# Feed-forward gate and up products as three rounded products of high and low parts

**Profiler page.** The page is one execution under the profiler, slowest core; times in us unless marked ns, Lnnn a source line. Parts: engine busy times, 40 slices in busy tenths (PEclk is TensorE's granted clock), DMA queues, the critical chain, the costliest instruction groups (busy, mean ns, idle before and its releaser), DMA issues.

```text
span 3984.3 us, 166527 instructions
## 1 busy us (share of the span) xinstructions
PE 3702.1 (93%) x68864; PEld 2421.5 (61%) x68864; DVE 2896.7 (73%) x4240; ACT 2819.8 (71%) x4583; POOL 2597.3 (65%) x1946
## 2 busy tenths in 40 slices
PE   6998968999999999999999999999999999999997
PEld 2444425666666666666666666666666666666664
DVE  5666636777777777777778778777677777777875
ACT  3666646777777777777777777777677777777774
POOL 3212117777787777777777877777767777767672
PEclk7999978999999999999999999999999999999998
DMA  0000015555555555555555555555555555555553
GB/s 31 2 3 3 3 46 172 168 162 152 165 169 157 166 155 158 156 163 168 155 162 154 169 159 166 158 157 171 150 165 157 159 156 172 161 156 169 155 153 102
DMA packets 371436, 548.41 MB, mean 138 GB/s; under 512 B 57697, under 2 KB 268257, under 8 KB 370273
## 3 DMA queue, kind: packets, MB, share of 16 engines
q1 hardware_dynamic: 370272, 537.37, 47.1%
q10 hardware_dynamic: 384, 0.00, 0.0%
HBM read 21.50 MB, written 4.19 MB: 6 GB/s over the span
## 4 chain that ended last, share of the span: by engine, by line
PE 52%; DVE 10%; ACT 7%; issue 5%; DMA 5%; SPq 4%; POOL 2%; DVEq 0%; POOLq 0%; ACTq 0%
PE s_psum L1399 7%; PE ov_psum L1429 5%; PE ow_psum L1452 5%; PE ov_psum L1378 5%; PE t_psum L1440 4%; DVE qk_t L1594 3%; PE qk_psum L1491 3%; PE t_psum L1411 3%; SPq L998 3%; PE qk_psum L1502 3%; PE qk_psum L1343 2%; PE qk_psum L1345 2%; PE qk_psum L1344 2%; PE s_psum L1481 2%; DMA swapped<-xn 2%
## 5 line engine op out<-in xcount | busy, mean ns | idle before, releaser
L1117 POOL TENSOR_TENSOR swapped<-swapped,rope 128x512 f32<-128x512 f32 x768 | 1129.4, 1491 | 833.0 <-DMA swapped<-xn 822.7
L1594 DVE SCALAR_TENSOR_TENSOR qk_t<-norms,z 128x1024 f32<-128x1024 f32 x384 | 600.1, 1563 | 15.7 <-DMA norms<-rnx 10.9
L1213 ACT ACTIVATE v_in<-t_psum 128x512 f32<-128x512 f32 x384 | 229.0, 596 | 457.9 <-PE t_psum L1367 457.2
L1125 POOL TENSOR_TENSOR z<-z,swapped 128x512 f32<-128x512 f32 x384 | 547.3, 1425 | 0.0
L1123 POOL TENSOR_TENSOR z<-z,swapped 128x512 f32<-128x512 f32 x384 | 543.9, 1416 | 0.0
L1601 DVE TENSOR_REDUCE mx<-s_psum 128x8 f32<-128x512 f32 x384 | 265.7, 692 | 369.5 <-PE s_psum L1399 369.5
L1579 DVE TENSOR_TENSOR z<-qk_psum,rope 128x1024 f32<-128x1024 f32 x384 | 466.4, 1215 | 2.6 <-ACT xn L1178 2.3
L1429 PEld LDWEIGHTS ov_psum<-v_sh,pT 64*32 64x32 f32 x12288 | 323.8, 106 | 195.9 <-issue 195.7
L1178 ACT ACTIVATE xn<-qk_psum 128x1024 f32<-128x1024 f32 x384 | 392.0, 1021 | 67.3 <-PE qk_psum L1345 62.7
L1183 ACT ACTIVATE ln_std<-xn 128x1024 f32<-128x1024 f32 x384 | 407.3, 1061 | 12.2
L1429 PE MATMUL ov_psum<-v_sh,pT 64*32 64x65 f32 x12288 | 382.3, 220 | 35.1 <-DMA v_sh<-v_in 15.5
(11 more groups left out here) (158 smaller groups left out, 8158.6 us busy)
## 6 DMA issues: line engine op xcount, KB each, us to landing
swapped<-xn SPq DMA_DIRECT2D x768, 256.0 KB
norms<-rnx SPq DMA_DIRECT2D x1536, 128.0 KB
v_sh<-v_in SPq DMA_DIRECT2D x384, 195.0 KB, 3.0
v_sh<-v_in SPq DMA_DIRECT2D x288, 65.0 KB, 3.5
stage<-in_w_qkv SPq DMA_DIRECT2D x68, 128.0 KB
ln_x<-xres SPq DMA_DIRECT2D x48, 128.0 KB
ln_x<-xres SPq DMA_DIRECT2D x48, 127.8 KB
w_o<-in_w_o SPq DMA_DIRECT2D x12, 256.0 KB, 3.1
```

Source lines behind the costliest of these rows:

```text
L1117: pool.tensor_tensor(x, x, rope[:, q, 1, :], ALU.mult).then_inc(other_ready, 1)
L1125: pool.tensor_tensor(z[:, k, 1, :], z[:, k, 1, :], swapped[:, k, 1, :], ALU.add).then_inc(z_ready, 1)
L1594: dve.scalar_tensor_tensor(qk_t[:, k, :, WIN:WIN + S], rnb[:, k, :, :], RN_CLAMP, z[:, k, :, :], ALU.max, ALU.mult).then_inc(qk_ready, 1)
```

**Old kernel.**

| what | before |
|---|---|
| median of 3 runs | 4001.16 us (3990.89 to 4007.61) |
| profiled execution | 3986.07 us |
| its span | 3984.3 us |
| TensorE matmul busy | 3702.1 us (93%) |
| VectorE busy | 2896.7 us (73%) |
| ScalarE busy | 2819.8 us (71%) |
| GpSimd busy | 2597.3 us (65%) |
| mean granted TensorE clock | 0.971 |

**Reference program.**

```python
x = x + attention(layernorm(x))            # x: 8 batches x 512 rows x 128, causal, 16 heads of 8
y = x
for i in range(6):                         # 16 heads of 64, windows of 32
    y = local_attention(shift(y) @ Wqkv[i], q_scale[i], k_scale[i]) @ Wo[i] + y
    h = layernorm(shift(y)) * g[i] + b[i]  # 512 x 128 for each batch
    a, gate = split(h @ W1[i] + b1[i])     # 128 -> 2 x 341
    y = (a * gelu(gate)) @ W2[i] + b2[i] + y
return x + y                               # float32 throughout
```

**Patch.** The normalised rows are written by ScalarE twice, once in float32 and once rounded to F32R (`f_high`), and GpSimd subtracts the two into `f_low` at the start of its slot of step 5. GpSimd also splits the weights `w_1` once a layer into a high and a low part, from a staging place that the DMA fills in two pieces. Each gate and up product becomes three F32R products summed in PSUM: high x high, high x low rows, low x high rows. To make room, the exponentials are written over their inputs, and `pr`, `pT` and `root_sq` share other tiles.

```diff
@@ -749,11 +749,15 @@
         CHUNK = 256
         part = ExitStack()
         stage = sb(part, "stage", [128, 2, CHUNK])
-        norms = sb(part, "norms", [128, 4 * S + 3 * 256])
+        norms = sb(part, "norms", [128, 4 * S + 2 * 256])
         w_hi = sb(part, "w_hi", [128, 3 * INNER], F32R)
         w_lo = sb(part, "w_lo", [128, 3 * INNER], F32R)
         w_o = sb(part, "w_o", [128, INNER // 128, D])
-        w_1 = sb(part, "w_1", [128, 2 * FF])
+        w_1 = sb(part, "w_1", [128, 2 * FF], F32R)
+        w1_low = sb(part, "w1_low", [128, 2 * FF], F32R)
+        w1_stage = sb(part, "w1_stage", [128, 2 * FF - S])
+        f_high = sb(part, "f_high", [128, S], F32R)
+        f_low = sb(part, "f_low", [128, S], F32R)
         w_2 = sb(part, "w_2", [128, 3, D])
         vec = sb(part, "vec", [128, NVEC])
         scale_col = sb(part, "scale_col", [128, 4])
@@ -767,9 +771,9 @@
         head_ones = sb(part, "head_ones", [128, WIN])
         band = sb(part, "band", [128, 256], BF16)
         rnx = sb(part, "rnx", [128, 2, 256])
-        pr = sb(part, "pr", [128, HALF, 2 * WIN])
-        pe_ = sb(part, "pe_", [128, HALF, 2 * WIN])
-        pT = sb(part, "pT", [128, 4, 128])
+        pr = ln_sq[:, 1, :].rearrange("p (h d) -> p h d", h=HALF)
+        pe_ = pr
+        pT = xn[:, 7, :].rearrange("p (i t) -> p i t", i=4)
         o_t = sb(part, "o_t", [128, 2, 4, WD])
         oT = sb(part, "oT", [128, 2, 4, 128])
         v_in = sb(part, "v_in", [128, 2, T, HALF, WD + 1])
@@ -781,10 +785,12 @@
         raw = xn[:, 0:4, :].rearrange("p (k q) t -> p k q t", k=2)
         sq = ln_std[:, :, :]
         rnb = norms[:, 0:4 * S].rearrange("p (k q t) -> p k q t", k=2, q=2)
-        log_ss, root, root_sq = (norms[:, 4 * S + 256 * i:4 * S + 256 * i + 256] for i in range(3))
+        log_ss, root = (norms[:, 4 * S + 256 * i:4 * S + 256 * i + 256] for i in range(2))
+        root_sq = log_ss
+        W1_PARTS = ((0, S, flat(stage[:, :, :])), (S, 2 * FF, w1_stage[:, :]))
         f_x, f_root = (ln_x[:, i, :] for i in range(2))
         f_c, f_v = (ln_c[:, i, :] for i in range(2))
-        f_sq, f_xn = (ln_sq[:, i, :] for i in range(2))
+        f_sq = ln_sq[:, 0, :]
         gel = xn[:, 4:7, :]
         tables_n = swapped[:, 0, :, :].rearrange("p q t -> p (q t)").rearrange("p (j f d) -> p j f d", j=T, f=4)
         tables_d = z[:, :, :, :].rearrange("p k q t -> p (k q) t")
@@ -807,6 +813,10 @@
         scale_in = sem("scale_in")
         gain_in = sem("gain_in")
         w1_in = sem("w1_in")
+        w1_hi_ready = sem("w1_hi_ready")
+        w1_ready = sem("w1_ready")
+        fx_ready = sem("fx_ready")
+        flow_ready = sem("flow_ready")
         w2_in = sem("w2_in")
         part_ready = sem("part_ready")
         w_hi_ready = sem("w_hi_ready")
@@ -879,7 +889,7 @@
         CHUNKS = (0, INNER, V_AT, V_AT + 256, 256, INNER + 256, V_AT + 512, V_AT + 768,
                   512, INNER + 512, 768, INNER + 768)
         NC = len(CHUNKS)
-        first_stage = [(pe_, pr)[i // 2][:, 4 * (i % 2):4 * (i % 2) + 4, :].rearrange("p h d -> p (h d)") for i in range(4)]
+        first_stage = [flat((pr, pT)[i // 2][:, :, :])[:, CHUNK * (i % 2):CHUNK * (i % 2) + CHUNK] for i in range(4)]
 
         @dataclass(frozen=True)
         class Span:
@@ -1034,7 +1044,8 @@
                         if s == 16:
                             since(sp, hid_ready, l * B * 3)
                             alone(sp)
-                            sp.dma_start(w_1[:, :], w1[l, :, :]).then_inc(w1_in, 16)
+                            for lo, hi, home in W1_PARTS:
+                                sp.dma_start(home, w1[l, :, lo:hi]).then_inc(w1_in, 16)
                         if s == 17:
                             since(sp, ffn_done, l * B)
                             alone(sp)
@@ -1136,6 +1147,22 @@
                     pool.wait_ge(xs_parts_ready, (l * B + b) * 2 + 2)
                     alone(pool)
 
+                def split_w1(l):
+                    pool.wait_ge(w1_in, l * 32 + 32)
+                    alone(pool)
+                    for lo, hi, home in W1_PARTS:
+                        pool.tensor_copy(w_1[:, lo:hi], home).then_inc(w1_hi_ready, 1)
+                    pool.wait_ge(w1_hi_ready, l * 2 + 2)
+                    alone(pool)
+                    for lo, hi, home in W1_PARTS:
+                        pool.tensor_tensor(w1_low[:, lo:hi], home, w_1[:, lo:hi], ALU.subtract).then_inc(w1_ready, 1)
+
+                def low_rows(f):
+                    pool.wait_ge(fx_ready, f + 1)
+                    pool.wait_ge(xn_ready, f + 1)
+                    alone(pool)
+                    pool.tensor_tensor(f_low[:, :], f_root, f_high[:, :], ALU.subtract).then_inc(flow_ready, 1)
+
                 def normalise_rows(f):
                     pool.wait_ge(fr_ready, f + 1)
                     pool.wait_ge(fsq_ready, f + 1)
@@ -1151,6 +1178,11 @@
                         sine_tables(l)
                         if span is HEAD:
                             split_chunk(l, 5)
+                    b = span.batch(s, 5)
+                    if b is not None:
+                        if s < U and b % B == 0 and span.live(0):
+                            split_w1(l)
+                        low_rows(l * B + b)
                     if s % PAIRS == 3 and span.live(s) and span.live(s + 5):
                         low_part(l, s // PAIRS + 1)
                     if span.live(s):
@@ -1239,7 +1271,8 @@
                     act.wait_ge(fn_ready, f + 1)
                     act.wait_ge(gain_in, (layer_of(l, b) + 1) * 16)
                     alone(act)
-                    act.activation(f_xn, f_c, ACT.Identity, bias=vec[:, 1:2], scale=vec[:, 0:1]).then_inc(xn_ready, 1)
+                    act.activation(f_root, f_c, ACT.Identity, bias=vec[:, 1:2], scale=vec[:, 0:1]).then_inc(fx_ready, 1)
+                    act.activation(f_high[:, :], f_c, ACT.Identity, bias=vec[:, 1:2], scale=vec[:, 0:1]).then_inc(xn_ready, 1)
 
                 def keep_gate(l, b, c):
                     f, m = l * B + b, FC[c]
@@ -1467,19 +1500,23 @@
                         ins = nc.tensor.matmul(spare[:, h, :], mean_w[:, :], halves(x)[:, h, :], start=True, stop=True)
                     ins.then_inc(done, 1)
 
+                def w1_products(at, m):
+                    high, low = (w[:, at:at + m] for w in (w_1, w1_low))
+                    return (high, f_high[:, :]), (high, f_low[:, :]), (low, f_high[:, :])
+
                 def gate_up(l, b, c, s, span):
                     f = l * B + b
                     if c == 0:
-                        pe.wait_ge(xn_ready, f + 1)
-                        pe.wait_ge(w1_in, (layer_of(l, b) + 1) * 16)
+                        pe.wait_ge(flow_ready, f + 1)
+                        pe.wait_ge(w1_ready, (layer_of(l, b) + 1) * 2)
                     else:
                         pe.wait_ge(gate_read, f * 3 + c)
                     pe.wait_ge(sub_ready, span.count(l, s - 3))
                     alone(pe)
                     at = FF + 128 * c
-                    for h in range(2):
-                        ins = nc.tensor.matmul(spare[0:FC[c], h, :], w_1[:, at:at + FC[c]], halves(f_xn)[:, h, :],
-                                               start=True, stop=True)
+                    for i, (w, x) in enumerate(w1_products(at, FC[c])):
+                        for h in range(2):
+                            ins = nc.tensor.matmul(spare[0:FC[c], h, :], w, halves(x)[:, h, :], start=i == 0, stop=i == 2)
                     ins.then_inc(gate_done, 1)
 
                 def up(l, b, chunks, s, span):
@@ -1488,8 +1525,9 @@
                     since(pe, hid_ready if chunks[0] else ffn_done, f * 3 + 2 if chunks[0] else f)
                     alone(pe)
                     for c in chunks:
-                        nc.tensor.matmul(qk_psum[0:FC[c], c % 2, :], w_1[:, 128 * c:128 * c + FC[c]], f_xn,
-                                         start=True, stop=True).then_inc(up_done, 1)
+                        for i, (w, x) in enumerate(w1_products(128 * c, FC[c])):
+                            ins = nc.tensor.matmul(qk_psum[0:FC[c], c % 2, :], w, x, start=i == 0, stop=i == 2)
+                        ins.then_inc(up_done, 1)
 
                 def down(l, b, s, span):
                     f = l * B + b
```

**After the run.** New time over old: 1.1105, so slower.

The kernel after takes 4445.02 us (median of 4 runs, 4436.77 to 4452.06) against 4004.39 us before (4 runs): a ratio of 1.1105, with a 95% interval of 1.1069 to 1.114. It is 441 us slower. The profiled execution has a span of 4444.0 us, and the mean granted TensorE clock fell from 0.971 to 0.921.

What follows compares the result with a forecast made beforehand. TensorE was taken to set the pace in the six layers. The sum, 48 x (6.5 - 1 - 0.9) = 221 us, plus 20 us for the weight split, led to a forecast of 4235 us, between 4130 and 4320.

Steps and rivals of the forecast that it cites:

- The place in GpSimd's list: Low-rows subtraction behind GpSimd's previous rotation, which a DMA released: TensorE asks at 1987.1 and stands until about 1994.5.
- The size of a stall: TensorE's wait for the low rows at a batch's first gate product: 6.5 us, in each of 48 batches.
- the rotation gets faster while VectorE stands: GpSimd's rotation during the stall: its first two products may take 2.5 instead of 3.48 us.
- The 1 us given back per stall: Later work of the slot finds its inputs ready, so perhaps 1 us of each 6.5 us stall returns.
- The gain of the products: Cheaper gate and up passes on TensorE: about 0.15 us for each of six products, 0.9 us a batch, 43 us in all.

**Why the prediction was wrong in size and right in the cause.**

The kernel became 441 us slower (4004.39 to 4445.02 us). The cause is one wait: TensorE's first gate product of each of 48 batches needs rows that GpSimd computes only after the previous slot's rotation, which follows a DMA. With that wait and its subtraction added to the kernel before, and nothing else changed, the kernel took 4447.89 us; with the subtraction and its wait left out of the kernel after, it took 4072.80 us. A stall costs twice: TensorE stands, and then works at the low clock.

- **The place in GpSimd's list was right.** The forecast was that GpSimd runs almost a slot behind TensorE, so that work put at the start of its slot arrives late. In the trace of after the rounded rows of one batch are ready at 2243.84, GpSimd starts the subtraction at 2249.39, behind its rotation, and TensorE stands 7.32 us. The same subtraction on VectorE, which is on time, gave 4116.14 us; on GpSimd one slot earlier, ahead of that rotation, it gave 4163.72 us.
- **The size of a stall was a little low.** I said 6.5 us. The usual stall of after is 7.25 us (the median of 32). The first of a layer is about 10, where the weight split stands ahead of the subtraction, and in ten batches it is 8.9 us on average: there GpSimd also splits a piece of the next layer's projection weights first (a cast and a subtraction, 1.3 us), which the prediction had not counted. The trace of after has 377 us for all, against 48 x 6.5 + 20 = 332 us. I was right that the rotation gets faster while VectorE stands: its two products took 2.49 us together instead of 3.48. The Trainium skill, in GPSIMD Engine Reference, section 1 (Specifications), says that GpSimd shares its SBUF interfaces with VectorE and contends with VectorE's instructions of two SBUF inputs; by that rule, the trace agrees.
- **The step that failed is the clock, a term missing from the sum.** I costed the stall as idle time only. While TensorE stands, the granted clock falls to 0.5 (1.2 GHz), and behind the stall it stays there for 3.7 to 6.9 us of the gate products and what follows, in all of 47 batches looked at; in the kernel before that happens in none of 47. In the kernel with the wait and its subtraction alone, the same matmuls took 112 us longer than before, 2.3 us a stall. The Trainium skill describes this in TensorE: Matmul & The Clock Gate, section "HAM oscillation — how this bites in real kernels": a wait that recurs in each turn of a loop throttles the array again each time, and the next work starts at the low clock. The trace agrees, with 0.5 in the window from 2252 to 2256 us, right behind the stall that ends at 2250.80. The profile before already had the sign: the mean granted clock was 0.971, and it was between 0.7 and 0.8 in the two of 40 slices in which TensorE was busy 60 to 70% (the first line is TensorE's busy share in tenths, the second the clock in tenths).

```profile
PE   6998968999999999999999999999999999999997
PEclk7999978999999999999999999999999999999998
```

- **The 1 us given back per stall was too much.** I expected later work of the slot to find its inputs ready. With the wait and its subtraction alone, 472 us of stalls and slow matmuls made a span 459 us longer: 13 us came back, 0.3 us a stall, less than the 20 us by which executions of the kernel before differ. TensorE was busy 93% of the span before, which leaves little slack; that this is the reason was not tested.
- **The gain of the products was about right on TensorE, but did not reach the end.** I put it at 43 us, 0.15 us for each product. At the full clock, from the start of a product to the start of what follows (medians), a gate product took 0.81 instead of 0.96 us and an up product 0.77 instead of 0.86: three of each make 0.72 us a batch, about 35 us in all. TensorE's busy time also differs by 3814.2 - 3779.3 = 35 us between the kernel with the wait and its subtraction alone and the kernel after. The stalls grew by 17 us between the two, for the weight split, so that their times, 4447.89 and 4445.02 us, hardly differ. The change would not be a gain even without the low rows: with them left out it took 4072.80 us, as 53.3 us of waits for the weight split and 23.5 us for ScalarE's second write outweigh what the products save.

Together: the terms of the forecast add up to 241 us (the forecast of 4235 us is only 234 above 4001). With the missing clock (112), the larger stalls (45), the return that did not come (35) and the smaller gain (8) that makes 441 us. That it meets the measured 441 us to the microsecond is luck: the terms come from single profiled executions, whose spans differ by 460 us, as the one of before was 18 us faster than the median of its runs. They are good to about 20 us.

**What to carry to other kernels.**

Before you give work to an engine because it is idle a third of the time, read where its list stands when the consumer asks: an engine that trails by a slot through a DMA is idle and late at once, and each request behind that DMA costs the whole lag. Put the work on the engine whose list is there when the operand appears, or ahead of the step that waits for the transfer. When you cost a recurring stall of a busy TensorE, add the slow matmuls behind it: here 112 us on top of 360 us of stalls. Short stalls are not free of it: with 2.5 us a batch, TensorE's busy time was still 53 us longer than before.

**What the runs showed of the hardware.**

- Behind a stall of TensorE of 6.5 us or more the granted clock stayed at 0.5 for 3 to 7 us, batch after batch; the work behind it cost 2.3 us more each time (3814.2 against 3702.1 us of busy time for the same 68,864 matmuls, in the kernel with the wait and its subtraction alone). With the subtraction one slot earlier, stalls of 2.5 us a batch, the low clock came in 36 of 47 batches and TensorE was busy 3755.2 us. With it on VectorE, stalls of 1.6 us in 42 batches and 9.7 us in six, it came in 13 of 47 and TensorE was busy 3702.6 us.
- Two GpSimd products of 128x512 took 2.49 us together while VectorE stood and 3.48 us beside VectorE's 128x1024 operation of two SBUF inputs. In all of the kernel before, such a product (`swapped<-swapped,rope`) took 1.28 us where that operation was not running and 1.99 us where it overlapped it by more than 0.5 us (medians).
